# Values of two key tiles in a row, with 16 buffers of exponentials: one attention stage of a two-layer kernel

**Profile.** One profiled execution on the slowest core, in us unless ns is written; L12 is line 12 of the kernel. 1 busy time (PEld: TensorE's weight loads), 2 busy tenths in 40 slices (PEclk: granted clock), 3 DMA queues, 4 the chain that ended last, 5 costly groups with the idle time before them and its releaser, 6 DMA issues.

```text
span 854.3 us, 14654 instructions
## 1 busy us (share of the span) xinstructions
PE 705.5 (83%) x5097; PEld 359.5 (42%) x5097; DVE 638.5 (75%) x1395; ACT 450.4 (53%) x922; POOL 197.2 (23%) x195
## 2 busy tenths in 40 slices
PE   4428788797987999979899899999886899899980
PEld 1116323231232234423444344445333456799880
DVE  7534899899898998997777878577643496888724
ACT  4110324360763877725175377687875356287751
POOL 7900000000000000007231040311101057367670
PEclk9655768695896999977699699799978799599996
DMA  6998310100101010000132031211202301144435
GB/s 154 154 215 161 80 45 1 45 1 11 33 7 53 2 54 3 3 1 2 40 79 60 25 77 39 58 45 33 57 2 99 99 31 49 57 60 69 61 32 151
DMA packets 58810, 47.98 MB, mean 56 GB/s; under 512 B 5745, under 2 KB 52465, under 8 KB 58257
## 3 DMA queue, kind: packets, MB, share of 16 engines
q1 hardware_dynamic: 47986, 37.31, 17.8%
q0 software_dynamic: 10752, 9.73, 7.7%
HBM read 27.89 MB, written 18.94 MB: 55 GB/s over the span
## 4 chain that ended last, share of the span: by engine, by line
PE 50%; DVE 22%; DMA 10%; ACT 6%; issue 6%; POOL 4%; SPq 2%; ACTq 0%; POOLq 0%; DVEq 0%
PE bank L1614 15%; PE bank L1599 12%; DVE part_max L1152 8%; PE bank L1580 5%; DMA acc_d<-arena,add_to 5%; ACT arena L961 3%; DMA k_d<-arena 3%; PE bank L1541 2%; PE bank L1531 2%; PE bank L1603 2%; POOL in_segment L856 2%; PE bank L1584 2%; PE bank L1713 1%; POOL acc_d L893 1%; PE bank L1565 1%
## 5 line engine op out<-in xcount | busy, mean ns | idle before, releaser
L961 ACT ACTIVATE arena<-bank 128x512 f32<-128x512 f32 (+3 forms) x640 | 295.7, 538 | 213.0 <-PE bank L1599 161.8
L1152 DVE TENSOR_REDUCE part_max<-bank 128x1 f32<-128x512 f32 (+3 forms) x640 | 353.6, 604 | 62.8 <-PE bank L1580 35.5
L1580 PE MATMUL bank<-k_stack,q_stack 60*128 60x512 bf16 (+3 forms) x640 | 201.3, 408 | 57.7 <-DVE part_max L1152 37.0
L1599 PE MATMUL bank<-q_stack,k_stack 60*128 60x512 bf16 (+3 forms) x640 | 170.2, 377 | 15.4 <-ACT arena L961 9.9
L1614 PE MATMUL bank<-arena,v_aug 128*32 128x512 f32 (+3 forms) x1280 | 157.1, 564 | 0.6
L1599 PEld LDWEIGHTS bank<-q_stack,k_stack 60*128 60x128 bf16 x640 | 44.9, 95 | 170.6 <-ACT arena L961 149.1
L1580 PEld LDWEIGHTS bank<-k_stack,q_stack 60*128 60x128 bf16 x640 | 53.4, 97 | 121.1 <-DVE part_max L1152 91.3
L856 POOL DMA_INDIRECT in_segment<-cand_at_d,row_of x16 | 15.3, 954 | 306.2 <-DVE segment_of L1244 301.7
L1584 PE MATMUL bank<-hide_q,ident_b 64*128 64x128 bf16 x512 | 70.9, 242 | 0.0
L893 POOL DMA_INDIRECT acc_d<-arena,add_to x39 | 60.7, 1556 | 36.8 <-ACT arena L1041 29.3
L873 POOL DMA_INDIRECT sums_d<-arena,token_of x16 | 25.5, 1592 | 149.4 <-DVE arena L1259 133.4
(11 more groups left out here) (262 smaller groups left out, 827.7 us busy)
## 6 DMA issues: line engine op xcount, KB each, us to landing
arena<-in_fc_dram SPq DMA_DIRECT2D x32, 256.0 KB, 2.8
q_stack<-q_d SPq DMA_DIRECT2D x8, 384.0 KB, 7.5
rows_d<-arena SPq DMA_DIRECT2D x3, 890.5 KB, 6.8
lay1b<-rows_d SPq DMA_DIRECT2D x13, 205.5 KB, 2.8
acc_d<-zeros SPq DMA_DIRECT2D x2, 1088.0 KB, 5.3
q_stack<-in_w_dram SPq DMA_DIRECT2D x1, 2048.0 KB, 9.2
arena<-acc_d SPq DMA_DIRECT2D x8, 256.0 KB, 4.9
q_d<-arena SPq DMA_DIRECT2D x4, 384.0 KB, 8.2
```

The costliest lines, as they stand in the source:

```text
L961: act.activation(probsT[:, n % NP, lo:QC], bank[2 + n % 3][:, lo:QC], ACT.Exp).then_inc(probsT_ready, 1)
L1152: dve.reduce_max(part_max[:, k % 3, j % 2 * (G // 2) + j // 2, a, kc:kc + 1], bank[MAX_BANKS[n % 3]][:, 0:w], AX.X).then_inc(max_read, 1)
L1580: mm = pe.matmul(bank[MAX_BANKS[n % 3]][:, 0:w], q_stack[rows, c, slot, P * a:P * (a + 1)], k_stack[rows, g, QC * kc:QC * kc + w], start=T ...
L1599: mm = pe.matmul(bank[2 + n % 3][:, lo:QC], k_stack[rows, g, P * kt:P * (kt + 1)], q_stack[rows, c, slot, lo:QC], start=True, stop=True)
```

**Old kernel.**

| | us |
|---|---|
| median of 3 runs | 855.21 (855.12 to 860.21) |
| the profiled execution | 856.12 |
| its span, first to last instruction | 854.3 |
| busy in it: TensorE matmuls | 705.5 (83%) |
| VectorE | 638.5 (75%) |
| ScalarE | 450.4 (53%) |
| mean granted TensorE clock | 0.835 of full |

**Computes.**

```
q = (x @ Wq + bq) -> (4 kv heads, G = 4, S, 8);  k, v -> (4 kv heads, S, 8)
scores = einsum('bhgqd,bhkd->bhgqk', q, k) / sqrt(8) + slopes * (key - query), causal
attn = softmax(scores);  out = (attn @ v) @ Wo + bo
...  # then: 16 experts that choose their top 128 tokens each (rms norm, gelu),
...  # silu, a layer norm, an RWKV recurrence, and a top-2-of-8 mixture of experts with a shared one
```

**Patch.** The order places the pv of two key tiles of the same pair (head, chunk) directly one after the other. A pv may be placed only once the exp products of both tiles are placed. The ring of exponentials grows from 8 buffers to 16; its second half lies in `lay1b`, a tile that the second layer uses later. Two weights of the order change too: exp products lose the head start of 1.0 in urgency, and side work gets 2.0 in place of 1.0.

```diff
-NP = 8
-STREAM, TOPK_EVERY, EXP_FIRST, VALUES_LATE, SIDE_LATE = 1 / 2200, 4, 1.0, 0.8, 1.0
+NP = 16
+STREAM, TOPK_EVERY, EXP_FIRST, VALUES_LATE, SIDE_LATE = 1 / 2200, 4, 0.0, 0.8, 2.0
...
-        if at["pv"] < len(quads):
-            options.append(((NP - at["exp"] + G * at["pv"]) * VALUES_LATE, "pv", at["pv"]))
+        m = at["pv"]
+        if m < len(quads):
+            second = m + 1 < len(quads) and quads[m + 1][0] == quads[m][0]
+            if at["exp"] >= G * (m + 1 + second):
+                options.append(((NP - at["exp"] + G * m) * VALUES_LATE, "pv", m))
...
         emit((kind, i))
+        if kind == "pv" and second:
+            at["pv"] = i = m + 1
+            emit((kind, i))
...
-        probsT = part(0, NP, QC)
+        probs_here, probs_there = part(0, NP // 2, QC), lay1b[:, 1024:1024 + NP // 2 * QC].rearrange("p (a b) -> p a b", b=QC)
+
+        def probsT(n, lo):
+            half, i = divmod(n % NP, NP // 2)
+            return (probs_here, probs_there)[half][:, i, lo:QC]
```

More of the change, by code:

```diff
@@ L960, in _ @@
                         act.wait_ge(pv_done, (n - NP) // G + 1)
-                    act.activation(probsT[:, n % NP, lo:QC], bank[2 + n % 3][:, lo:QC], ACT.Exp
+                    act.activation(probsT(n, lo), bank[2 + n % 3][:, lo:QC], ACT.Exp
                                    ).then_inc(probsT_ready, 1)
@@ L1614, in _ @@
                         mm = pe.matmul(bank[5][BLK * j:BLK * (j + 1), lo:QC], v_aug[:, kt, g, :],
-                                       probsT[:, (G * n + j) % NP, lo:QC], start=(kt == 0),
+                                       probsT(G * n + j, lo), start=(kt == 0),
                                        stop=(kt == TPC * (c + 1) - 1))
```

**Forecast.** The prediction took VectorE to bound the attention early and TensorE late. Some 43 late pairs saving 0.25 us each gave 9 us off, with nothing early or from the weights: 846 us, range 834 to 861.

**After the run.** Slower: a run takes 1.8% more time than it did.

The changed kernel took 871.16 us (median; 867.19 to 874.51), the kernel before 855.16 us beside it: a ratio of 1.0181, with a 95% interval of 1.0141 to 1.022. The prediction was 846 us, and its range ended at 861.

A forecast was written before the change was run, and what follows sets the result against it.

The forecast's parts named there:

- Late, TensorE is full: Late attention: TensorE busy 48.61 us of 50 at full clock, VectorE 35.42, so saved switches come off the end.
- 0.25 us for a switch, 43 pairs, 9 us: Attention after 350 us: some 43 pairs each save 0.25 us for a switch there and back, 9 us off the end.
- Early I count no gain: Attention ahead of 350 us: VectorE sets the pace, and the 16 buffers free only ScalarE, which has slack; no gain.
- The named way to the other side: VectorE starves at 17 of 37 early pairs at low clock, 1.0 us each: 17 us lost, 863 us; slower over 1%: 0.18.
- The new weights of the order I count as nothing: Order of the attention's products: the changed weights for exp products and side work were given no effect on the time.

**Why the prediction was wrong.**

**The main cause.** Values groups (the pv matmuls of one key tile) in pairs cost time because they bunch the max and exp products between them. These fill one half of the array's rows each and have three PSUM banks a kind, which VectorE (max) and ScalarE (exp) read and so free. With a single group after about four exp products, the readers empty banks while TensorE does values, and TensorE more often finds them free when it comes back. With pairs there are about eight exp products between groups, TensorE runs into full banks and goes at the readers' pace, and then the pair is so long that the readers run dry: at full clock three banks hold 1.57 us of exponentials or 1.89 us of reductions, a single group takes 1.00 us and a pair 1.85. With the order of before kept product for product, the first group of each pair moved to its partner and 16 buffers in place of 8, the kernel took 889.6 us against 855.7 (ratio 1.0393). Exp products that start the moment their bank is read went from 119 to 278 of 640 there, and VectorE's idle time before its reductions of max products from 54.9 to 86.6 us. Taking the pairing out of the change, buffers and weights kept, gave 850.0 us, 21 us under the 871.2 us of the change; such exp products are 121 without the pairing and 182 with it, such max products 210 and 287. The Trainium skill, "Perfetto Trace Analysis", section Optimization Strategy, says that gaps which repeat on the engine that should be saturated can mean too few PSUM buffers for the next tile; the trace agrees in so far as the paired kernel's weight loads of exp products waited 0.39 us each, twice in a row, for ScalarE in the middle of a bunch; no run had more banks.

**"Late, TensorE is full": the step that failed.** The prediction read 48.61 us busy of 50 as a TensorE whose every saved switch comes off the end, and put nothing for what the longer stretch of max and exp products would wait. In the order of before, pairing cost 18.2 us in the part after 400 us, the stretch that was to bring most of the forecast gain of 9 us. The busy time hides slack: with the same matmuls TensorE was busy 499.4 us of the stage before and 512.0 us after. Of the 1,280 max and exp products 441 started alone before (no other within 0.1 us) and 607 after. A values group taken from its place, 1.00 us long at full clock in one stretch laid side by side, shortened that stretch by only 0.33 us: it had filled time in which the banks were being read. The Trainium skill, "TensorEngine Tiling (Array Packing)", section PSUM Bottleneck, says that tiling speeds up TensorE but not the emptying of PSUM; the runs agree, as a ScalarE with its busy time cut from 328 to 185 us, by leaving out three quarters of most exponentials, took some 9 us off the price of pairing (34 to 25 us).

**"0.25 us for a switch, 43 pairs, 9 us": right in kind, lost in sum.** At full clock a pair took 1.85 us where two single groups take 2.00, so 0.15 us is saved inside it. Over the whole attention, in the order of before, the intervals that hold groups shrank by 1.6 us together, and the intervals that never held one grew by 37.2 us.

**"Early I count no gain": early there was a loss.** The prediction had VectorE set the pace early, up to some 350 us, and nothing change. In the order of before with pairs, the same products took 16.6 us longer between 100 and 400 us of the old time (5.4, 6.1 and 5.1 by hundreds), about half of the loss.

**The named way to the other side: right in part, too small.** It had VectorE starve at pairs that meet the lower clock and gave 863 us; the measured time is 871. Only 11 of 80 pairs began at half clock, 6 of them early, not 17 of 37 early ones, though around one of them VectorE was idle for 3.44 us. What it missed is that the readers also ran dry at full clock (VectorE 2.20 us around one pair), and that the bunch between pairs costs TensorE waits as well.

**"The new weights of the order I count as nothing": mis-sized.** Together with the 16 buffers and without the pairs they made the kernel 1% faster (850.0 us, ratio 0.9899); with the pairs and the buffers kept, the new weights alone were worth 13 us (871.2 against 884.6 us with the old ones).

**What fell on the way.** The new order puts pairs close behind their exponentials, and TensorE's weight loads for values waited 48.3 us for ScalarE against 6.0. A plan that waits for both tiles' exponentials cut that wait to 24.9 us and gave 872.9 us all the same. The wait was visible and is not the cause.

**What stays open.** How much of the remaining 25 us a quicker VectorE, or more banks, would take away. With a quick ScalarE pairing adds 28.9 us ahead of max products that start the moment their bank is read and 16.6 us ahead of such exp products, and all other intervals without a group shrink by 6.0 us. That points to VectorE first, and to the banks and not TensorE itself, but no run made VectorE quick or added a bank. Putting two max or two exp products inside each pair made it slower still (913.3 and 902.7 us), and why the max products cost so much is not known.

**What to carry to other kernels.**

Where one engine feeds two readers through rings of a few PSUM banks, try to keep exclusive work on it in pieces shorter than the banks last (here 1.57 and 1.89 us), spread between the pieces that fill them; bunching it to save switches traded 0.15 us here for longer waits on both sides. Before counting a saving on an engine that is 97% busy, look at what the busy records are: how many half-array products run alone, and how many start the moment a reader frees their bank (119 to 278 here). The sum of the weight loads' waits misleads: those of exp products for ScalarE fell from 148.7 to 106.4 us while the kernel lost 34 us. When a change carries new weights of a plan, run it once without its main idea: here the small parts were the gain, 1%, and the idea the loss.

**What was not expected of the hardware.**

- Removing a values group of 1.00 us from a stretch of a nearly always busy TensorE gave back 0.33 us there.
- Making ScalarE's exponentials nearly twice as quick (busy 328 to 185 us) took, together with 16 buffers in place of 8, only about 1% off the kernel with single groups (846.2 against 856.7 us), and left about three quarters of the price of pairing.
- Max products put between the two values groups of a pair cost 0.5 us a pair there (103.8 - 71.1 = 32.7 us over the 61 pairs that got some) and gave back 5.4 us behind it; exp products in their place cost 30.3 us and gave back 22.8.
- A product that writes a PSUM bank starts some 0.06 us after the read that frees it has ended, where that read is what it waited for.
